# Graph attention and a routed feed-forward layer on one core: the first feed-forward layer with 512 tokens moving

## The edit

Two groups to a stage of the first layer.

Group 0 keeps its own first layer. Groups 1 to 12 are taken in six stages of two groups, with 512 tokens moving in each first-layer matmul and one PSUM bank for each 128 hidden channels. The GELUs of a stage go to slots of 512 tokens; the high and low halves of each group are made from them later, into places that take turns. The loads of the normalised tokens, the second-layer order on TensorE and the places of the routing on ScalarE and VectorE follow.

```diff
+        wide_slot = [edges_sb[:, 0:2 * Q * 4].bitcast(F32), o_sb[:], slots(ALL, 2), gelu_sb[:]]
+        h_wide = [... 16:16 + FT * Q ... for s in (xn_hi, xn_lo)]
+        def split_hidden(b):
+            at = (b + 1) % 2 * B
+            return h_first if b == 0 else [s[:, :, at:at + B] for s in h_wide]
+        def hidden_slot(b, p):
+            return pair_slot[p] if b == 0 else wide_slot[p][:, :, (b + 1) % 2 * B:(b + 1) % 2 * B + B]
+        def gelus_to(w, f):
+            return FP + FT * (w - 1) + f + 1
...
 # TensorE
-            def hidden(b, p):
-                at = (b + 1) % 2
-                pe.wait_ge(xhatT_in[at], 32 * (b // 2 + 1))
...
-                at_least(pe, gelu_done, FP * (b - 1) + p + 1)
-                for i in range(2):
-                    f = slice((2 * p + i) * P, (2 * p + i + 1) * P)
-                    for k in range(KC):
-                        mm = split_product(hidden_ps[p][:, i * B:(i + 1) * B], (w1T[0][:, k, f], w1T[1][:, k, f]),
-                                           (q_narrow[at][0][:, k], q_narrow[at][1][:, k]), k == 0, k == KC - 1)
-                mm.then_inc(hidden_ready, 1)
+            def hidden(w):
+                pe.wait_ge(xhatT_in[w % 2], 64 * ((w + 1) // 2))
+                tokens_hi, tokens_lo = q_wide(w)
+                for i in range(FT):
+                    f = slice(i * P, (i + 1) * P)
+                    pe.wait_ge(gelu_done, gelus_to(w, i - 4))
+                    for k in range(KC):
+                        mm = split_product(hidden_ps[i % 4], (w1T[0][:, k, f], w1T[1][:, k, f]),
+                                           (tokens_hi[:, k], tokens_lo[:, k]), k == 0, k == KC - 1)
+                    mm.then_inc(hidden_ready, 1)
...
             for b in range(GROUPS_OF_QUERIES - 1):
-                for p in range(FP):
-                    hidden(b + 1, p)
-                if b == 3:
+                if b == 0 or b % 2 == 1 and b < 10:
+                    hidden((b + 1) // 2 + 1)
+                if b in (0, 3):
+                    turn_xhat(11 if b == 0 else 12)
+                if b in (1, 5):
+                    logits(11 if b == 1 else 12)
+                if b == 2:
                     ranks(2)
-                if b in (1, 4):
-                    turn_xhat(11 if b == 1 else 12)
-                if b in (2, 5):
-                    logits(11 if b == 2 else 12)
                 if b == 7:
                     ranks(last - 1)
                 if b == 10:
                     ranks(last)
                 output(b)
...
 # ScalarE
+            def gelu(w, f):
+                act.wait_ge(hidden_ready, gelus_to(w, f))
+                act.wait_ge(hidden_split, FP if w == 1 else FP * (2 * w - 2) + f // 2 + 1)
+                if w == 1:
+                    act.wait_ge(w2_split, FP)
+                a.activation(wide_slot[f // 2][:, f % 2], hidden_ps[f % 4], ACT.Gelu, bias=b1_sb[:, f:f + 1]) \
+                    .then_inc(gelu_done, 1)
             def hidden_hi(b, p):
-                act.wait_ge(gelu_done, FP * b + p + 1)
-                at_least(act, hidden_used, FP * (b - 1) + p + 1)
+                act.wait_ge(gelu_done, p + 1 if b == 0 else gelus_to((b + 1) // 2, 2 * p + 1))
...
+                    act.wait_ge(hidden_used, FP * (b - 2) + p + 1)
...
+            for w in range(1, GROUPS_OF_QUERIES // 2 + 1):
+                for f in range(FT):
+                    gelu(w, f)
+                if w in (1, 3):
+                    router_hi(11 if w == 1 else 12)
+                if w == 2:
+                    normalise(12)
+                if w in (4, 6):
+                    router_exps(len(BATCHES) - (2 if w == 4 else 1))
+                for b in (2 * w - 1, 2 * w):
+                    for p in range(FP):
+                        hidden_hi(b, p)
...
 # VectorE
             for b in range(GROUPS_OF_QUERIES):
                 for p in range(FP):
                     hidden_lo(b, p)
+                if b == 2:
+                    take_logits(11)
+                if b == 4:
+                    router_lo(12)
+                if b == 6:
+                    take_logits(12)
                 if b > 0:
                     result(b - 1)
...
                 if b == 1:
                     moments(12)
-                if b in (2, 5):
-                    router_lo(11 if b == 2 else 12)
-                if b == 3:
-                    take_logits(11)
-                if b == 4:
+                    router_lo(11)
+                if b == 2:
                     gate_ranks(2)
...
```

More of the change, by code:

```diff
@@ L92, in build @@
         xhat = sb("xhat", [P, 2, D], F32)
+        gelu_sb = sb("gelu_sb", [P, 2 * Q], F32)
         ident = sb("ident", [P, P], F32)
@@ L119, in slot, with slots @@
             return ring[:, (g % RING) * W:(g % RING + 1) * W]
+        def slots(g, n):
+            assert g % RING + n <= RING
+            return ring[:, (g % RING) * W:(g % RING + n) * W]
         def q_wide(blk):
@@ L167, in build @@
         pair_slot = [s.rearrange("p (f b) -> p f b", f=2) for s in pair_slot]
-        hT_hi, hT_lo = (s[:].rearrange("p t d -> p (t d)")[:, 16:16 + FT * B].rearrange("p (f b) -> p f b", f=FT)
-                        for s in (xn_hi, xn_lo))
+        wide_slot = [edges_sb[:, 0:2 * Q * 4].bitcast(F32), o_sb[:], slots(ALL, 2), gelu_sb[:]]
+        wide_slot = [s.rearrange("p (f b) -> p f b", f=2) for s in wide_slot]
+        h_wide = [s[:].rearrange("p t d -> p (t d)")[:, 16:16 + FT * Q].rearrange("p (f b) -> p f b", f=FT)
+                  for s in (xn_hi, xn_lo)]
+        h_first = [s[:].rearrange("p t d -> p (t d)")[:, 32 + FT * Q:32 + FT * (Q + B)].rearrange("p (f b) -> p f b", f=FT)
+                   for s in (xn_hi, xn_lo)]
+        def split_hidden(b):
[5 more added lines that the diff above has]
+            return FP + FT * (w - 1) + f + 1
         y_sb = block_max[:].rearrange("p (t d) -> p t d", t=2)
@@ L212, in build @@
         xhatT_stored = sem("xhatT_stored")
+        first_xhatT_in = sem("first_xhatT_in")
         xhatT_in = [sem(f"xhatT_in{i}") for i in range(2)]
@@ L415, in store_xhatT, with load_first_xhatT, load_xhatT @@
                     sp.dma_start(half[c], part.bitcast(F32).rearrange("p k b -> p (k b)")).then_inc(xhatT_stored, 16)
-            def load_xhatT(b):
-                at = (b + 1) % 2
-                if b < 2:
-                    sp.wait_ge(scores_ready, ALL - UNITS * (1 - b))
-                else:
[L422 to L425, removed]
+            def load_first_xhatT():
+                sp.wait_ge(scores_ready, ALL - UNITS)
+                sp.wait_ge(xhatT_stored, 32)
+                for half, part in zip(xhatT_out, q_narrow[1]):
+                    sp.dma_start(part.bitcast(F32).rearrange("p k b -> p (k b)"), half[0]).then_inc(first_xhatT_in, 16)
+            def load_xhatT(w):
+                if w == 1:
+                    sp.wait_ge(scores_ready, ALL - UNITS)
+                elif w == 2:
+                    sp.wait_ge(scores_ready, ALL)
+                    sp.wait_ge(hidden_ready, FP)
+                else:
+                    sp.wait_ge(hidden_ready, gelus_to(w - 2, FT - 1))
+                sp.wait_ge(xhatT_stored, 32 * (2 * w + 1))
+                for i in range(2):
+                    for half, part in zip(xhatT_out, q_wide(w)):
+                        sp.dma_start(part[:, :, i * B:(i + 1) * B].bitcast(F32),
+                                     half[2 * w - 1 + i].rearrange("p (k b) -> p k b", k=KC)).then_inc(xhatT_in[w % 2], 16)
             def load_w1(p):
@@ L445, in _ @@
                 else:
-                    load_xhatT(0)
+                    load_first_xhatT()
                     load_w1(0)
@@ L491, in _ @@
             load_final(12)
-            load_xhatT(3)
             for b in range(GROUPS_OF_QUERIES - 1):
@@ L496, in _ @@
                     store_xhatT(11 if b == 1 else 12)
+                if b == 0 or b in (1, 3, 5):
+                    load_xhatT(3 + (b + 1) // 2)
                 sp.wait_ge(out_ready, 2 * b + 2)
                 sp.dma_start(out[b * B:(b + 1) * B].rearrange("(t p) d -> p t d", p=P), final(b)).then_inc(stored, 16)
-                if b + 4 < GROUPS_OF_QUERIES:
-                    load_xhatT(b + 4)
             b = GROUPS_OF_QUERIES - 1
@@ L834, in ranks, with first_hidden @@
                 mm.then_inc(ranks_ready, 1)
-            def hidden(b, p):
-                at = (b + 1) % 2
-                pe.wait_ge(xhatT_in[at], 32 * (b // 2 + 1))
-                if b == 0:
-                    pe.wait_ge(masked, ALL)
-                    pe.wait_ge(w1_split, p + 1)
-                at_least(pe, gelu_done, FP * (b - 1) + p + 1)
+            def first_hidden(p):
+                pe.wait_ge(first_xhatT_in, 32)
+                pe.wait_ge(masked, ALL)
+                pe.wait_ge(w1_split, p + 1)
                 for i in range(2):
@@ L846, in hidden @@
```

(58 more changed lines are left out.)

## The computation

```python
# x: (3327, 256) float32, adj: (3327, 3327) bool, about 0.5% true
x = x + attention(layernorm(x), adj, Wq, Wk, Wv)    # masked softmax over neighbours
x = x + ffn(layernorm(x))

def ffn(x):                                         # T = 3327 tokens, H = 256, FFN = 1024
    probs_full = softmax(x @ router_w.T)            # 64 experts
    probs, idx = top_k(probs_full, 2)
    # a token's place in its expert's queue decides whether it is kept (256 places)
    # all experts share w1, b1, w2, b2
    h = gelu(x @ w1.T + b1)                         # first layer, 1024 hidden channels
    y = h @ w2.T + b2                               # second layer
    return y * (sum of the gates that are kept)
```

## The kernel as it stood

| what | before |
|---|---|
| time, median of 3 runs | 705.18 us (704.73 to 705.57) |
| the profiled execution's own time | 704.99 us |
| its span in the profile | 703.2 us |
| TensorE busy | 692.2 us, 98%, 4062 matmuls |
| VectorE busy | 507.0 us, 72% |
| ScalarE busy | 341.2 us, 49% |
| GpSimd busy | 342.8 us, 49% |
| TensorE in 555 to 680 us of the span | busy 125.00 of 125.00 us, granted clock 1.00 |
| VectorE and ScalarE in 555 to 680 us | 70.33 us and 70.42 us busy |

### Its profile

One profiled execution on the slowest core, in us unless ns is written; L12 is line 12 of the kernel. 1 busy time (PEld: TensorE's weight loads), 2 busy tenths in 40 slices (PEclk: granted clock), 3 DMA queues, 4 the chain that ended last, 5 costly groups with the idle time before them and its releaser, 6 DMA issues.

```text
span 703.2 us, 11437 instructions
## 1 busy us (share of the span) xinstructions
PE 692.2 (98%) x4062; PEld 605.0 (86%) x4062; DVE 507.0 (72%) x961; ACT 341.2 (49%) x636; POOL 342.8 (49%) x334
## 2 busy tenths in 40 slices
PE   6999999999999999999999999999999999999998
PEld 5778888888888888888888888888989999999998
DVE  6997766767677688778778787787888654574745
ACT  3666443353443444443443534434466855565552
POOL 3859494845657365662848456474675400000000
PEclk9999999999999999999999999999999999999999
DMA  8101110120111102111111201122032722222111
GB/s 273 45 17 34 54 34 30 38 88 19 56 39 60 46 20 75 34 52 39 50 47 36 88 20 60 32 64 76 16 119 90 271 91 90 76 92 76 61 46 47
DMA packets 32073, 45.70 MB, mean 65 GB/s; under 512 B 3984, under 2 KB 17040, under 8 KB 32016
## 3 DMA queue, kind: packets, MB, share of 16 engines
q1 hardware_dynamic: 32016, 44.97, 20.2%
HBM read 31.33 MB, written 13.63 MB: 64 GB/s over the span
## 4 chain that ended last, share of the span: by engine, by line
PE 93%; POOL 3%; DVE 2%; issue 1%; DMA 0%; ACT 0%; SPq 0%; DVEq 0%; POOLq 0%; ACTq 0%
PE score_ps L645 12%; PE score_ps L643 12%; PE score_ps L644 12%; PE attn_ps L754 9%; PE attn_ps L755 9%; PE attn_ps L759 9%; PE attn_ps L643 5%; PE attn_ps L644 5%; PE attn_ps L645 5%; POOL pT_lo L580 1%; PE qr_ps L793 1%; PE qr_ps L795 1%; PE qr_ps L794 1%; PE shift_ps L643 1%; PE max_ps L643 1%
## 5 line engine op out<-in xcount | busy, mean ns | idle before, releaser
L580 POOL TENSOR_TENSOR pT_lo<-ring,pT_hi 128x512 fp32r<-128x512 f32 x163 | 211.5, 1304 | 194.2 <-ACT ring L1021 194.1
L1020 ACT ACTIVATE pT_hi<-ring 128x512 fp32r<-128x512 f32 x169 | 106.2, 628 | 242.3 <-DVE ring L1326 221.2
L1212 DVE SCALAR_TENSOR_TENSOR ring<-edges_sb,score_ps 128x512 f32<-128x512 uint8 x169 | 115.7, 685 | 104.7 <-PE score_ps L645 93.3
L643 PE MATMUL score_ps<-qT_hi,xnT_hi 128*128 128x512 f32 (+1 forms) x470 | 167.4, 356 | 1.3 <-DVE ring L1212 0.7
L645 PE MATMUL score_ps<-qT_hi,xnT_lo 128*128 128x512 f32 (+1 forms) x470 | 166.5, 354 | 0.0
L644 PE MATMUL score_ps<-qT_lo,xnT_hi 128*128 128x512 f32 (+1 forms) x470 | 165.5, 352 | 0.0
L754 PE MATMUL attn_ps<-pT_hi,xn_hi 128*128 128x512 f32 (+1 forms) x310 | 118.7, 387 | 0.0
L755 PE MATMUL attn_ps<-pT_hi,xn_lo 128*128 128x512 f32 (+1 forms) x310 | 115.1, 376 | 0.0
L1021 ACT ACTIVATE ring<-ring 128x512 f32<-128x512 f32 x169 | 104.1, 616 | 0.0
L643 PEld LDWEIGHTS score_ps<-qT_hi,xnT_hi 128*128 128x128 f32 x470 | 88.3, 188 | 15.4 <-DVE xnT_lo L1157 1.2
L644 PEld LDWEIGHTS score_ps<-qT_lo,xnT_hi 128*128 128x128 f32 x470 | 88.3, 188 | 13.1
(11 more groups left out here) (215 smaller groups left out, 1129.3 us busy)
## 6 DMA issues: line engine op xcount, KB each, us to landing
edges_sb<-in_edges SPq DMA_DIRECT2D x26, 256.0 KB, 2.7
xhatT_out<-r_sb SPq DMA_DIRECT2D x26, 256.0 KB, 2.3
edges_sb<-in_edges SPq DMA_DIRECT2D x13, 320.0 KB, 2.9
x<-in_x SPq DMA_DIRECT2D x13, 256.0 KB, 2.8
x_out<-x SPq DMA_DIRECT2D x13, 256.0 KB, 2.0
qT_hi<-xhatT_out SPq DMA_DIRECT2D x13, 256.0 KB, 2.8
qT_lo<-xhatT_out SPq DMA_DIRECT2D x13, 256.0 KB, 3.0
ring<-x_out SPq DMA_DIRECT2D x13, 256.0 KB, 5.3
```

What stands on the lines that cost most here:

```text
L580: g.tensor_tensor(pT_lo[:, h % 3], slot(h), pT_hi[:, h % 3], ALU.subtract).then_inc(probs_split, 1)
L643: pe.matmul(out_ps, lhs[0], rhs[0], start=start, stop=False)
L1020: a.activation(pT_hi[:, h % 3], slot(h), ACT.Exp, scale=1 / TINY).then_inc(exp_hi_out, 1)
L1212: v.scalar_tensor_tensor(out=slot(s), in0=edges_here, scalar=1.0, in1=score_ps[s % 2][:], op0=ALU.subtract, op1=ALU.add).then_inc(masked, 1)
```

## Measured

Change in run time: +2.0%.

| | before | after |
|---|---|---|
| time, median (range), 6 runs each | 705.02 us (704.69 to 705.57) | 718.91 us (717.6 to 719.97) |
| ratio, 95% interval | | 1.0195 (1.0184 to 1.0205) |
| the profiled execution's own time | 704.99 us | 717.6 us |
| its span | 703.2 us | 715.7 us |
| TensorE busy | 692.2 us, 4062 matmuls | 693.7 us, 3774 matmuls |

A forecast was written before the change was run, and what follows sets the result against it. It took TensorE to bound the feed-forward part, its matmuls following without a gap. Its terms, 0.5 + 8.0 + 3.4 = 11.9 us, gave 717 us; it predicted 716.5 us, between 711 and 720.5, with 0.92 for slower by over 0.2%.

The forecast's parts named there:

- The width is worth nothing: First-layer matmuls: a wide one costs 0.229 us, two narrow ones 0.227 us, so nothing is gained; +0.5 us in the sum.
- Waits for the b2 adds: Back-to-back second layers sharing two PSUM banks: four full waits, about 0.8 us at groups 1-2 and 9-10; 8.0 us.
- The full wait: Between second layers at groups 3-4, 5-6, 7-8, 10-11: two adds of 1.27 us plus TensorE drain and signals, 1.6 us.
- GELU waits in two stages: GELUs wait for VectorE's low halves; routing overruns the 5.5 us slack at two stages, by 1.3 and 2.1 us: 3.4 us.
- the two terms that the prediction names: On VectorE before the low halves: the group's result, 1.7 us, and routing pieces of about 3.4 us, against 5.5 us slack.

## Looking back

### Why the prediction was right

It said 716.5 us, slower; the kernel took 718.91 us, 13.9 us more than before. The main cause is the new order: second-layer products of two groups stand back to back and share two PSUM banks. TensorE waits there six times for VectorE's adds of b2, 8.7 us in the trace. The second cause is that the GELUs of a stage wait for low halves that VectorE makes behind routing work, 3.5 us. With both kinds of wait taken away (neighbouring groups in different banks, the routing of the last two batches moved in VectorE's order) and the wide matmuls kept, the kernel took 704.67 us, ratio 0.9993 (0.9984 to 1.0002) to the kernel before.

- **"The width is worth nothing", +0.5 us.** Right in kind, with the sign missed. The prediction took the distance of wide matmuls from the attention scores, 0.229 us, against 2 x 0.113 us. In the new stages it is 0.229 us too, with one stretch at 0.234 us. But 0.113 us was read in one group. In six of the twelve groups before, the narrow matmuls start 0.118 us apart. So the twelve narrow first layers took 66.38 us, and the six wide stages without waits 65.99 us: the term is -0.4 us. In the kernel after, less its waits, it is +0.1 us. With narrow matmuls in the new order the kernel took 718.14 us, so the width makes neither the loss nor a gain.
- **The same distance by a page.** The Trainium skill gives the gap between two matmuls, taken by themselves, as N / 2.4 + 2.5 ns at the full clock, about 216 ns for 512 columns (page "TensorE: Matmul & The Clock Gate", section "Back-to-back issue gap"). The trace has 229 ns for 512 columns and 113 or 118 ns for 256, with products from fp32r halves and a new weight for each. The two differ, and the measurement decides. By an estimate from that page two matmuls of 256 columns take 218 ns, and the width would be worth 288 x 0.0025 = 0.7 us.
- **Waits for the b2 adds, 8.0 us.** Right, and 8.7 us in the trace. The full wait was put at 1.6 us and is 1.60 us, four times. At the two places where the ranks (short matmuls of the routing) stand between the products, 0.8 us each were expected. They cost 0.84 and 1.45 us, since the last ranks take only 0.15 us and cover next to nothing.
- **GELU waits in two stages, 3.4 us.** Right in place and size: 1.4 and 2.1 us in the fourth and sixth stage. But the two terms that the prediction names do not give them: taking a group's second layer out of its banks and adding it to the residual, 1.7 us, and the routing, 3.4 us, are 5.1 us. That lies within the 5.5 us that TensorE can work ahead in four PSUM banks. The trace has routing of 3.3 and 4.0 us, and behind it about 0.8 us for the low half and 0.7 us for the GELU before TensorE starts again. With the routing put behind the low halves the waits are gone and the kernel took 713.97 us.
- **What was left out** is the granted clock. The profiled span grew by 12.5 us where 11.9 us were worked out, but the median rose by 13.9 us. Five of ten runs of the kernel after have a mean clock of 0.998 in place of 1.000 and take 1.6 us more. The prediction had priced idle time as idle time alone. In the kernel where only the adds were taken out of the way, a wait of 3.49 us is followed by seven distances of 0.42 to 0.59 us, at a granted clock of 0.50. In the kernel after itself this was not traced, so there the cause of the 1.6 us is open.

Taking one kind of wait away alone need not give back what it shows. Without the waits for the adds, 8.7 us by the trace, the kernel gained 5.9 us, because TensorE then met the VectorE queue sooner and its waits for GELUs grew from 3.0 to 6.4 us. Without the waits for the GELUs, 3.5 us by the trace, it gained 4.9 us, or 3.8 us if only runs at a mean clock of 1.000 are compared.

### What to carry to other kernels

Before making a matmul wider, read the distance between starts at both widths from the trace: if two narrow ones cost what a wide one does, the width is worth nothing and only the new order counts. When two stages that alternated are grouped in pairs, ask for each pair what used to stand between the writer of a buffer and its reader; here 5.5 us of first layer hid a 1.6 us turn of two banks. Side work in an in-order queue has to stand behind what the main engine needs next, and idle time on TensorE can cost again in its clock, as it did here behind a wait of 3.49 us.

### What the runs showed of the hardware

- The clock can fall in the middle of a busy kernel. After 3.49 us of waiting, wide matmuls started 0.43 us apart for 3.16 us, at a granted clock of 0.50; then it was 1.00 again. The Trainium skill (page "TensorE: Matmul & The Clock Gate", section "Wait — 56ns, not 53.3ns?") has 426.7 ns for 512 columns at 1.2 GHz, and the trace agrees with 0.43 us.
- Six waits to a run, of 0.68 to 1.44 us, left the mean clock at 1.000 in all four runs of the kernel that had only these. With a longest wait of about 1.8 us, the kernel after ran at 1.000 in five executions and at 0.998 in five, and the kernel with different banks and later routing in three and two. The narrow kernel in the new order, with a longest wait of 1.88 us, ran at 1.000 in four of four. The kernel before, with no such wait, had 0.999 in two of the 23 runs taken beside the experiments. So a mean a little under 1.000 does not by itself show that a wait caused it.
- The first distance after a wait is longer also at full clock: 0.34 in place of 0.23 us after the 1.15 us wait, and 0.22 in place of 0.12 us for the narrow ones.
- The same matmul does not always have the same distance at a granted clock of 1.00: 0.113 us in some groups and 0.118 us in others for 256 columns, 0.229 and 0.234 us for 512. No run here shows what sets it.
